# Loading output tile 3 and the second batch's sums at other steps, and a first QK product ahead of the second turn of x

**Profile.** One profiled execution on the slowest core, in us unless ns is written; L12 is line 12 of the kernel. 1 busy time (PEld: TensorE's weight loads), 2 busy tenths in 40 slices (PEclk: granted clock), 3 DMA queues, 4 the chain that ended last, 5 costly groups with the idle time before them and its releaser, 6 DMA issues.

```text
span 691.5 us, 16007 instructions
## 1 busy us (share of the span) xinstructions
PE 666.0 (96%) x6096; PEld 411.1 (59%) x6096; DVE 576.6 (83%) x990; ACT 413.2 (60%) x855; POOL 313.4 (45%) x403
## 2 busy tenths in 40 slices
PE   3999999998899999999999999999999999899998
PEld 2888888886345554554454455444545533588886
DVE  6799999997899999999999999999999920555664
ACT  5133332332138888888888898888889898322221
POOL 1287667768203652642734623222322545234440
PEclk9999999999559999999999999999999999999999
DMA  8126655857945543444343434344344331254442
GB/s 310 52 87 183 183 153 167 214 165 212 287 158 142 136 116 114 120 111 121 116 131 100 123 118 110 114 122 126 107 120 115 94 113 54 77 155 145 130 141 74
DMA packets 102060, 93.64 MB, mean 135 GB/s; under 512 B 11640, under 2 KB 81912, under 8 KB 101984
## 3 DMA queue, kind: packets, MB, share of 16 engines
q1 hardware_dynamic: 97856, 86.84, 43.2%
q10 hardware_dynamic: 2016, 3.67, 2.2%
q0 software_dynamic: 2112, 2.10, 1.3%
HBM read 57.44 MB, written 33.82 MB: 132 GB/s over the span
## 4 chain that ended last, share of the span: by engine, by line
PE 73%; DVE 15%; issue 7%; DMA 2%; POOL 1%; ACT 1%; SPq 0%; DVEq 0%; ACTq 0%; POOLq 0%
PE ps L1116 23%; PE ps L1151 21%; PE ps L1096 8%; PE ps L1030 5%; PE ps L1032 5%; PE ps L1031 5%; DVE stats L969 3%; PE ps L1092 3%; DVE qk_stat L914 2%; DVE qk L910 2%; PE ps L1038 2%; DVE x_stat L880 1%; DVE xt_lo L873 1%; DMA inv_in<-inv_dram 1%; DVE rest L889 1%
## 5 line engine op out<-in xcount | busy, mean ns | idle before, releaser
L969 DVE TENSOR_REDUCE stats<-ps 128x1 f32<-128x512 f32 (+3 forms) x608 | 360.8, 656 | 19.3 <-PE ps L1096 13.4
L796 ACT ACTIVATE probs<-ps 128x512 f32<-128x512 f32 (+2 forms) x640 | 309.1, 571 | 57.9 <-PE ps L1116 53.9
L1096 PE MATMUL ps<-first_k,first_q 54*128 54x128 bf16 (+3 forms) x1152 | 217.8, 283 | 5.1 <-DVE stats L969 4.7
L1116 PE MATMUL ps<-second_q,second_k 64*128 64x128 bf16 (+4 forms) x1152 | 202.7, 274 | 0.0
L1116 PE MATMUL ps<-first_q,first_k 54*128 54x512 bf16 (+3 forms) x768 | 193.8, 328 | 0.4 <-ACT probs L796 0.4
L684 POOL TENSOR_SCALAR_AFFINE_SELECT probs<-probs 128x256 f32<-128x256 f32 x256 | 103.0, 408 | 134.4 <-ACT probs L796 130.4
L1151 PE MATMUL ps<-probs,v_sb 128*32 128x512 f32 (+3 forms) x1536 | 156.8, 496 | 1.0 <-issue 0.6
L1116 PEld LDWEIGHTS ps<-first_q,first_k 54*128 54x128 bf16 x768 | 58.9, 95 | 112.7 <-ACT probs L796 100.3
L1096 PEld LDWEIGHTS ps<-first_k,first_q 54*128 54x128 bf16 x1152 | 94.4, 96 | 34.9 <-DVE stats L969 23.6
L1116 PEld LDWEIGHTS ps<-second_q,second_k 50*128 50x128 bf16 (+1 forms) x1152 | 91.5, 95 | 15.9 <-issue 0.2
L1030 PE MATMUL ps<-wqkv_hi,xt_hi 128*128 128x512 f32 x192 | 77.1, 401 | 0.0
(11 more groups left out here) (79 smaller groups left out, 823.7 us busy)
## 6 DMA issues: line engine op xcount, KB each, us to landing
parts_dram<-parts SPq DMA_DIRECT2D x48, 256.0 KB, 4.0
v_dram<-v_ext SPq DMA_DIRECT2D x16, 512.0 KB, 4.0
v_sb<-v_dram SPq DMA_DIRECT2D x16, 512.0 KB, 4.6
o_dram<-o_sb SPq DMA_DIRECT2D x32, 256.0 KB
first_q<-parts_dram SPq DMA_DIRECT2D x96, 64.0 KB
first_k<-parts_dram SPq DMA_DIRECT2D x96, 64.0 KB
second_q<-parts_dram SPq DMA_DIRECT2D x96, 64.0 KB
second_k<-parts_dram SPq DMA_DIRECT2D x96, 64.0 KB
```

What stands on the lines that cost most here:

```text
L796: act.activation(weights, scores, ACT.Exp, scale=SCALE).then_inc(exp_done, 1)
L969: dve.tensor_reduce(to, scores, AX.X, ALU.max).then_inc(max_taken, 1)
L1096: last = pe.matmul(ps[:, bank, r * cols:(r + 1) * cols], first_q[n % STACKS][rows, hp, i * P:(i + 1) * P], first_k[n % STACKS][rows, hp, k ...
L1116: return pe.matmul(ps[:, bank, r * cols + first:r * cols + last], stack_k[n % STACKS][rows, heads[r] // PAIR, kb * P:(kb + 1) * P], stack_ ...
```

**Starting point.**

| what | value |
|---|---|
| median of 3 runs | 690.82 us (690.52 to 693.12) |
| profiled execution | 693.19 us, span 691.5 us |
| TensorE busy | 666.0 us, 96% of the span |
| VectorE / ScalarE / GpSimd busy | 576.6 / 413.2 / 313.4 us |
| 30 to 60 us: TensorE / VectorE busy | 30.00 / 28.33 us |
| 172 to 204 us: granted TensorE clock | 0.50 |
| 600 to 615 us: TensorE busy, granted clock | 12.67 us, 0.89 |
| 615 to 680 us: TensorE / VectorE busy | 65.00 / 41.10 us |
| ScalarE cuts the high parts of K's and V's weights | from 12.14 us, 8 pieces |
| VectorE waits for the sums of batch 1 | 2.7 us, then inverts them at 600.52 us |

**Task.**

```python
h   = layernorm(x)
qkv = clip(h @ Wqkv.T, -8, 8);  q, k, v = split(qkv)
q, k = layernorm(q) * q_w + q_b, layernorm(k) * k_w + k_b
p   = softmax(causal(q @ k.T / 4 + alibi))          # per head
x   = x + (p @ v) @ Wout.T
Wq  = sum(alphas * bases, axis=0)                    # 4 sign matrices
x   = x + layernorm(x) @ Wq.T
```

**Modification.** In the first stage, the Q and K products of tile 0 are issued before tile 1 of x is turned; before, they came after it. VectorE and ScalarE cut K's weights between the statistics and the normalization of tile 1, and V's weights after it; tile 2 of x is measured and normalized right after V's weights. TensorE turns the identity 12 times at the start and 8 times after the turn of tile 0, into a bank of PSUM that is written over later. For the third stage, SyncE loads the residual, the attention output and the inverses of tile 3 in the last group, ahead of the last three stores of attention output; before, it loaded the latter two after them. The sums of batch 1 are loaded, inverted and stored two steps later.

```diff
@@ -520,14 +520,15 @@
                     sp.wait_ge(wout_ready, DC)
                     sp.wait_ge(wffn_ready, DC)
                     load_sums(0)
-                    for t in range(3):
+                    for t in range(4):
                         load_residual(t)
                     store_inverses(0)
                     sp.wait_ge(inv_stored, 16)
                     for t in range(AHEAD):
                         load_sums_of_tile(t)
-                    sp.wait_ge(att_ready, 1)
-                    load_sums_of_tile(AHEAD)
+                    for t in (AHEAD, AHEAD + 1):
+                        sp.wait_ge(att_ready, t - 1)
+                        load_sums_of_tile(t)
 
             def load_sums_of_tile(t):
 
@@ -557,14 +558,13 @@
             def output_step(s):
 
                 t = s + 4
-                if 3 <= t < TILES:
+                if AHEAD + 1 < t < TILES:
                     sp.wait_ge(att_ready, t - 1)
                     load_sums_of_tile(t)
 
                 t = s + 3
-                if 3 <= t < TILES:
-                    if t >= 4:
-                        sp.wait_ge(y_ready, t - 3)
+                if 4 <= t < TILES:
+                    sp.wait_ge(y_ready, t - 3)
                     load_residual(t)
 
                 t = s
@@ -572,11 +572,11 @@
                     sp.wait_ge(y_ready, t + 1)
                     sp.dma_start(out[t], y_out[t % 2][:]).then_inc(y_stored[t % 2], 16)
 
-                if s == -1:
+                if s == 0:
                     load_sums(1)
-                if s == 0:
+                if s == 2:
                     store_inverses(1)
-                if s == 1:
+                if s == 3:
                     sp.wait_ge(inv_stored, 16 * BATCH)
 
             run_outputs(sp, output_step)
@@ -721,14 +721,18 @@
                     mine = slice(i * D, (i + 1) * D)
                     act.activation(wqkv_hi[:, c, mine], wqkv_raw[:, c, mine], ACT.Copy).then_inc(wqkv_hi_ready, 1)
 
+            def deviate_x(t):
+
+                act.wait_ge(x_var, t + 1)
+                act.activation(x_sd[t % 2][:], x_mv[t % 2][:, 1:2], ACT.Sqrt, bias=eps[:]).then_inc(x_dev, 1)
+
             act.wait_ge(eps_ready, 1)
 
             def tile_step(s):
                 if s == -1:
                     high_weights(0)
                 if s == 0:
-                    high_weights(1)
-                    high_weights(2)
+                    deviate_x(2)
 
                 t = s + 1
                 if 0 <= t < TILES:
@@ -753,10 +757,15 @@
                                    ps[:, QKT_BANK:QKT_BANK + 2, :].rearrange("p i (c t) -> p i c t", c=DC),
                                    ACT.Copy).then_inc(hi_ready, 1)
 
+                if s == -1:
+                    high_weights(1)
+
                 t = s + 2
-                if 0 <= t < TILES:
-                    act.wait_ge(x_var, t + 1)
-                    act.activation(x_sd[t % 2][:], x_mv[t % 2][:, 1:2], ACT.Sqrt, bias=eps[:]).then_inc(x_dev, 1)
+                if 0 <= t < TILES and t != 2:
+                    deviate_x(t)
+
+                if s == -1:
+                    high_weights(2)
 
                 t = s - 2
                 if 0 <= t < TILES:
@@ -860,12 +869,30 @@
                     dve.tensor_tensor(wqkv_lo[:, c, mine], wqkv_raw[:, c, mine], wqkv_hi[:, c, mine].bitcast(F32),
                                       ALU.subtract).then_inc(wqkv_ready, 1)
 
+            def measure_x(t):
+
+                dve.wait_ge(x_loaded[t % 2], 16 * (t // 2 + 1))
+                dve.bn_stats(x_stat[:], x_in[t % 2][:]).then_inc(x_stats, 1)
+                wait_apart(dve, x_stats, t + 1)
+                dve.bn_aggr(x_mv[t % 2][:], x_stat[:]).then_inc(x_var, 1)
+
+            def norm_x(t):
+
+                dve.wait_ge(x_dev, t + 1)
+                dve.reciprocal(x_rs[t % 2][:], x_sd[t % 2][:]).then_inc(x_inv, 1)
+                dve.wait_ge(x_inv, t + 1)
+                if t >= 2:
+                    dve.wait_ge(xt_done, t - 1)
+                dve.tensor_scalar(xn[t % 2][:], x_in[t % 2][:], x_mv[t % 2][:, 0:1], x_rs[t % 2][:],
+                                  ALU.subtract, ALU.mult).then_inc(x_normed, 1)
+
             def tile_step(s):
                 if s == -1:
                     low_weights(0)
                 if s == 0:
-                    low_weights(1)
                     low_weights(2)
+                    measure_x(2)
+                    norm_x(2)
 
                 t = s + 1
                 if 0 <= t < TILES:
@@ -875,11 +902,10 @@
                                       ALU.subtract).then_inc(xt_ready, 1)
 
                 t = s + 2
-                if 0 <= t < TILES:
-                    dve.wait_ge(x_loaded[t % 2], 16 * (t // 2 + 1))
-                    dve.bn_stats(x_stat[:], x_in[t % 2][:]).then_inc(x_stats, 1)
-                    wait_apart(dve, x_stats, t + 1)
-                    dve.bn_aggr(x_mv[t % 2][:], x_stat[:]).then_inc(x_var, 1)
+                if 0 <= t < TILES and t != 2:
+                    measure_x(t)
+                if s == -1:
+                    low_weights(1)
 
                 t = s - 2
                 if 0 <= t < TILES:
@@ -892,14 +918,8 @@
                                       ALU.subtract).then_inc(rest_ready, 1)
 
                 t = s + 2
-                if 0 <= t < TILES:
-                    dve.wait_ge(x_dev, t + 1)
-                    dve.reciprocal(x_rs[t % 2][:], x_sd[t % 2][:]).then_inc(x_inv, 1)
-                    dve.wait_ge(x_inv, t + 1)
-                    if t >= 2:
-                        dve.wait_ge(xt_done, t - 1)
-                    dve.tensor_scalar(xn[t % 2][:], x_in[t % 2][:], x_mv[t % 2][:, 0:1], x_rs[t % 2][:],
-                                      ALU.subtract, ALU.mult).then_inc(x_normed, 1)
+                if 0 <= t < TILES and t != 2:
+                    norm_x(t)
 
                 t = s
                 if 0 <= t < TILES:
@@ -1038,16 +1058,28 @@
                     last = pe.transpose(ps[:, bank, place * P:(place + 1) * P], rows[:, c * P:(c + 1) * P], ident[:])
                 return last
 
+            def turn_x(t):
+
+                pe.wait_ge(x_normed, t + 1)
+                if t >= 1:
+                    pe.wait_ge(xt_ready, t)
+                turn(XT_BANK, xn[t % 2]).then_inc(xt_done, 1)
+
+            def keep_busy(times):
+
+                for _ in range(times):
+                    pe.transpose(ps[:, V_BANK, 0:P], ident[:], ident[:])
+
             pe.wait_ge(ident_ready, 1)
+            keep_busy(12)
 
             def tile_step(s):
 
                 t = s + 1
-                if 0 <= t < TILES:
-                    pe.wait_ge(x_normed, t + 1)
-                    if t >= 1:
-                        pe.wait_ge(xt_ready, t)
-                    turn(XT_BANK, xn[t % 2]).then_inc(xt_done, 1)
+                if 0 <= t < TILES and t != 1:
+                    turn_x(t)
+                if s == -1:
+                    keep_busy(8)
 
                 t = s
                 if 0 <= t < TILES:
@@ -1061,6 +1093,7 @@
                                        wqkv_hi[:, :, i * D:(i + 1) * D], wqkv_lo[:, :, i * D:(i + 1) * D])
                     last.then_inc(qk_done, 1)
                     if t == 0:
+                        turn_x(1)
                         pe.wait_ge(wqkv_ready, DC * 3)
                     if t >= 1:
                         pe.wait_ge(v_clipped, t)
```

**Estimate beforehand.** TensorE was taken to bound the kernel on both sides of the two places touched; 2.8 us at the start plus 4.1 us around 600 us made 6.9 us, hence 683.9 us, 8 times in 10 between 681.8 and 687.2.

**Outcome.** The edit saved 0.69% of the run time.

| | before | changed |
|---|---|---|
| median | 691.95 us (6 runs, 690.52 to 693.12) | 687.47 us (6 runs, 685.91 to 688.15) |
| ratio | | 0.9931, 95% interval 0.9919 to 0.9944 |
| profiled execution | 693.19 us, span 691.5 us | 687.23 us, span 685.4 us |
| TensorE busy | 666.0 us | 668.4 us |

The ratio is 4.8 us of 692 (3.9 to 5.6 us); the two medians themselves differ by 4.5 us. I had forecast 6.9 us.

What follows compares the result with a forecast made beforehand.

Steps and rivals of the forecast that it cites:

- 2.8 at the start: Tile 0's products in the first stage: V ends 3.2 us earlier, counted as 2.8 us because VectorE's work may hold the next turn.
- 4.1 around 600 us: Projection of tile 3: 2.33 us of waiting for data goes, with 1.6 us of low clock and some 0.2 us more.
- time won at the start reaches the end: From the start to the end: TensorE is busy throughout 30 to 60 us, so what is given back should reach the end.
- that the turns of the identity cost nothing and lift the clock: At the start: the turns fill TensorE's idle time, and with them tile 0's products run mostly at 2.4 GHz.
- The way to the other side: New short TensorE waits keep tile 0 at 1.2 GHz, 4.8 us, and the half-clock stretch lengthens: 693 us; slower had chance 0.03.
- The later steps of the sums: Around 600 us: VectorE loses the wait for batch 1's sums, which is off the path there; no time counted.

**Why the forecast had the direction and most of the mechanism, and too large a sum.**

The forecast was 6.9 us, 2.8 at the start and 4.1 around 600 us; 4.8 us were measured. It took for granted that time won at the start reaches the end. It does: the changed kernel is 2.4 us ahead of the kernel before at 30 us, at 195 us and at 219 us.

**Main cause: tile 3's load no longer waits behind the last stores.** In the kernel before, SyncE issued the load of tile 3's attention output at 591.60 us, behind the last store of attention output, and TensorE waited 2.33 us for what came of it; a stretch of 3.41 us at 1.2 GHz began while it worked on. With the load at 571.67 us there is neither, and TensorE is busy in all of 600 to 615 us at full clock (12.67 us at 0.89 before). The third stage's part of the change alone brought 3.8 us (ratio 0.9945), the start's part alone 2.1 us (0.9969). The forecast for this stretch was 4.1 us; against the profiled execution of the kernel before, the traces gave 4.2 us in all five kernels that had the whole of this part, whatever their start was, and 0.1 us in the kernel without it.

**The start was sized too high.** The forecast was 2.8 us, with Q's and K's products of tile 0 starting early and mostly at 2.4 GHz. They started 3.4 us earlier, but ten of them ran at 0.43 us instead of 0.23, and the lead was 2.4 us. Of that, about 0.6 us is no effect of the change: a kernel with the old start also led the profiled execution by 0.63 us, because Q's weights had come late in it (ScalarE began on them at 7.21 us there, at 6.66 to 6.85 us in seven other traces). By this estimate the start is worth about 1.8 us; alone it measured 2.1 us (1.2 to 3.1).

**The step that failed outright: that the turns of the identity cost nothing and lift the clock.** TensorE stood idle for 2.7 us after the first 12 turns and 1.2 us after the next 8; the clock rose at 4.61 us, fell at 8.02 and rose again at 14.85. In another kernel with the same 20 turns it did not rise at all before 14.20 us. It rose for good at 15.56 us without any turns and, in another kernel with nothing ahead of the products, at 14.16 us; with 20 turns at 14.20, 14.85 and 15.38 us. So 20 turns make no difference that stands out of this spread, and without them the kernel took 686.31 us, no more than with them. With 37 turns, which left idle only 0.35 and 1.2 us, the clock was up from 6.89 us, and the lead was larger by 0.5 us. The Trainium skill, page TensorE: Matmul & The Clock Gate, Part 1, says that "the default state is throttled, and activity releases the throttle", and that the point of release moves from run to run of one kernel. This case's traces agree with both: the 37 turns brought the rise to 6.89 us, and it came at 14.16 and 15.56 us in two kernels whose starts are the same.

**A cost that I did not see.** With 20 turns ahead, 0.5 to 0.6 us of the lead are lost near 240 to 250 us, with 37 turns 0.8 us; without them, or with them behind TensorE's last product, nothing. This took back a third of the 1.8 us. What joins them is open. TensorE's gap there is 0.23 to 0.27 us, less than the loss; two traces show it as a wait for a load, two as a wait for nothing the profile shows. The larger queue of instruction packets does run at other moments: its packets of 16 KB start at 226.5, 235.9 and 246.6 us in the changed kernel, and at 228.4, 239.2 and 249.6 in the same kernel without the turns. But in the changed kernel none starts in the gap at 249.4 us, and that the fetching causes the loss is not shown.

**The base was another kind of execution than the terms.** The 6.9 us were taken from 690.82 us, but the rows were those of an execution of 693.19 us. Of 22 further executions of the kernel before, 7 took 690.8 to 691.1 us with a mean granted clock of 0.975, and 15 took 691.7 to 694.7 us with 0.970; worked out as twice the missing share of a 691 us span, that is an estimated 35 against 41 us at half clock after the first rise. The profiled one was of the latter kind: 37.55 us from 170.9 us and 3.41 us from 604.4. Which stretch is shorter in the quick ones no trace shows. From profiled execution to profiled execution the difference is 693.19 - 687.23 = 5.96 us, and the sum holds: 2.4 at the start, 0.6 lost at 240 us, 4.2 around 600 us. That the ratio says 4.8 us is for the most part the 1.2 us by which 693.19 lies above the median of 691.95 us.

**The way to the other side did not come.** Half clock for all of tile 0 and a longer slow stretch in the middle were to give 693 us. Ten products ran at half clock and not 24, and the slow stretch was 37.55 us in both traces.

**The later steps of the sums** were put off the path: the forecast counted nothing for the load and inversion of batch 1's softmax sums. With these at their old steps the kernel took 687.26 us against 687.47, no difference in the times, but the trace shows 1.0 us less gained around 600 us: SyncE held tile 4's load back until the last store had landed (issued at 595.79 us instead of 589.76), and TensorE waited 0.5 us for what came of it. Where the other half was lost stays open. So of the 4.2 us, tile 3's load gave at least 3.2.

**What to carry to other kernels.**

Order the queue of an engine that issues loads by when each load is needed: a load behind a store that waits for the last result of a stage is a bubble at the start of the next stage. Here it was 2.3 us of waiting and, by estimate, 1.8 us more of low clock. Filler work for the clock must reach close up to the real work: with a gap of 2.7 us in it, 20 turns brought nothing that could be measured, and went with a loss of 0.5 to 0.6 us later. Before subtracting terms read in one execution, ask whether that execution is as long as the median from which they are subtracted.

**What the runs showed of the hardware that was not expected.**

- Waits of TensorE of 1.05 and 2.33 us, ending at 597.99 and 603.32 us, were followed by 3.41 us at 1.2 GHz. The fall came 1.1 us after work resumed in the kernel before and 0.3 us after it with the start's part alone. The 1.05 us wait without a second one, or with one of 0.5 us, was followed by none (six kernels).
- Twenty extra turns on TensorE in the first 10 us went with a loss of 0.5 to 0.6 us some 230 us later; the same 20 behind the last product with none.
- The profile gives the granted clock as 1.00 before its first record: for 8 to 15 us it says 1.00 in the kernel with its turns at the end, while the products from 11.10 to 14.08 us followed each other at 0.43 us. The spacing of products, not that number, tells the clock there.
